# Three loop passes of four chunks written out: an attention of eighteen iterations with no loop

## What was changed

The hardware loop goes. Each engine's program has iterations 1 to 16 written out after -1 and 0, so that every chunk number, wait value, address and batch index is a constant. The helpers that told loop iterations from written-out ones test the iteration's number instead. One wait of SyncE changes its step: in iteration 1, the load of chunk 3 waits for the last "M" step of iteration 0 where the loop's form waited by the formula of an "O" step. The order of the steps and the work of each iteration stay.

```diff
--- before.py
+++ after.py
@@ -157,6 +157,7 @@
 BANKED = {"T", "C", "NM", "Q", "M", "O", "GX", "GC", "R", "E", "DW", "DT", "DG", "DB", "DK", "GY", "TT"}
 SPLIT = {"T", "C", "Q", "E", "DG"}
 WB, SB = 4, 2
+LOADED = CPB * (B - 1)
 
 
 def steps_of(front, core, tail, new=False, table=STEPS, sums=False):
@@ -214,7 +215,7 @@
             return ENDINGS[id(table)][i - NCHUNK + 1]
         if i < 1:
             return STARTS[id(table)][i + 1]
-        return steps_of(i < NCHUNK - 1, i < NCHUNK, True, i < NCHUNK - 2, table, not self.static)
+        return steps_of(i < NCHUNK - 1, i < NCHUNK, True, i < NCHUNK - 2, table, i <= LOADED)
 
     def number(self, what, kinds):
 
@@ -495,22 +496,18 @@
             return i.number(what, BANKED)
 
         def bank_of(i, *what):
-            j = i if i.static else Chunk(0, 1)
-            return wbank[j.number(what, BANKED) % WB]
+            return wbank[i.number(what, BANKED) % WB]
 
         def iterations(eng, iteration):
 
             iteration(Chunk(0, -1))
             iteration(Chunk(0, 0))
-            with eng.Fori(0, B - 1) as b:
-                for c in range(CPB):
-                    iteration(Chunk(b, c + 1))
-            for c in range(CPB):
-                iteration(Chunk(B - 1, c + 1))
+            for n in range(1, NCHUNK + 1):
+                iteration(Chunk((n - 1) // CPB, (n - 1) % CPB + 1))
 
         def has_ln(i):
 
-            return not i.static or i.n + 2 < NCHUNK
+            return i.n + 2 < NCHUNK
 
         class OwnCount:
 
@@ -519,16 +516,8 @@
                 self.per, self.before, self.done, self.base = per, 0, 0, 0
 
             def begin(self, i):
-                if not i.static:
-                    if i.c == 1:
-                        self.before += self.done
-                    else:
-                        assert self.done == self.per, self.done
-                    self.base = (i.n - 1) * self.per + self.before
-                else:
-
-                    self.before += self.done + (self.per * (CPB * (B - 1) - 1) if i.n == NCHUNK - 3 else 0)
-                    self.base = self.before
+                self.before += self.done
+                self.base = self.before
                 self.done = 0
 
             def value(self):
@@ -569,7 +558,7 @@
                     return
                 if g % 2 and not i.is_(-1):
                     wait_alone(sp, "scores_ready", H * i.n + (g + 1) * HG)
-                if g % 2 or i.static:
+                if g % 2 or i.n < 1 or i.n > LOADED:
                     sp.wait_ge(sem("work_used"), use(i, "Q", g) + 1)
                 if g % 2:
                     stack_pair(g // 2)
@@ -597,19 +586,20 @@
                 if i.is_(0):
                     sp.wait_ge(sem("work_used"), use(i.plus(-1), "Q", KT - 1) + 1)
                     stack_pair(1)
-                if not i.static or 1 <= i.n <= NCHUNK - 3:
+                if 1 <= i.n <= NCHUNK - 3:
 
 
                     n = i.plus(2)
-                    wait_alone(sp, "work_used", use(i.plus(-1), "O", TPC - 1) + 1)
+                    last = ("O", TPC - 1) if i.n > 1 else ("M", KT - 1, TPC - 1)
+                    wait_alone(sp, "work_used", use(i.plus(-1), *last) + 1)
                     sp.dma_start(xt[n.slot][:],
                                  xv[bass.ds(n.n, 1), :, :, :].rearrange("a p t d -> p (a t) d"))\
                         .then_inc(sem(f"x_in{n.slot}"), 16)
-                if i.slot == 0 and 0 <= (i.n if i.static else 1) < NCHUNK:
+                if i.slot == 0 and 0 <= i.n < NCHUNK:
 
                     wait_alone(sp, "stack_built", i.batch + 1)
                     load_keys(sp, i.batch + 1, k_next, "keys_in")
-                if not i.static:
+                if 1 <= i.n <= LOADED:
                     load_piece(i)
                 for kind, *at in i.steps():
                     if kind == "Q":
```

## What the kernel has to compute

```python
def reference(x, ctx_512, Wq, bq, Wk, bk, Wv, bv, Wo, bo, gate_w, expert_w):
    # L0_xattn: q of layernorm(x), k and v of the context
    qh = (q @ Wq + bq).reshape(B, LQ, HEADS, D_K).transpose(0, 2, 1, 3)
    kh = (k @ Wk + bk).reshape(B, LKV, HEADS, D_K).transpose(0, 2, 1, 3)
    vh = (v @ Wv + bv).reshape(B, LKV, HEADS, D_K).transpose(0, 2, 1, 3)
    attn = softmax(einsum('bhqd,bhkd->bhqk', qh, kh) / sqrt(D_K))
    concat = einsum('bhqk,bhkd->bhqd', attn, vh).transpose(0, 2, 1, 3).reshape(B, LQ, D_MODEL)
    x = x + concat @ Wo + bo
    # L0_ffn: y = layernorm(x); one expert for each token
    chosen = argmax(einsum('bsh,eh->bse', y, gate_w))
    return x + y + (y @ expert_w[chosen].T)
```

## Where the time went without the edit

| | before |
|---|---|
| median time of 3 runs | 963.38 us (960.46 to 965.33) |
| profiled execution: time, span | 966.26 us, 964.4 us |
| mean granted clock of TensorE | 0.97 |
| busy PE / DVE / ACT / POOL | 907.3 / 770.7 / 556.9 / 523.9 us |
| instructions with a record | 27595 |

### Profiler output for the unedited kernel

One profiled execution on the slowest core, in us unless ns is written; L12 is line 12 of the kernel. 1 busy time (PEld: TensorE's weight loads), 2 busy tenths in 40 slices (PEclk: granted clock), 3 DMA queues, 4 the chain that ended last, 5 costly groups with the idle time before them and its releaser, 6 DMA issues. The chain is left out here.

```text
span 964.4 us, 27595 instructions
## 1 busy us (share of the span) xinstructions
PE 907.3 (94%) x8840; PEld 544.9 (57%) x8841; DVE 770.7 (80%) x1794; ACT 556.9 (58%) x928; POOL 523.9 (54%) x576
## 2 busy tenths in 40 slices
PE   5999999999899999989999999998897999999995
PEld 3457656566565655656565565665653555555552
DVE  8998889989698988969899898887885555555553
ACT  4686867768486686847768677684842111111110
POOL 2426464664546465454554645546452777777774
PEclk8998999999899999989999999999797999999998
DMA  9323142443414344242433524316544555555550
GB/s 314 103 61 101 51 144 62 138 103 99 146 46 136 88 121 130 68 137 58 136 93 105 142 72 115 96 35 194 212 162 117 167 175 170 164 168 168 173 171 18
DMA packets 81960, 119.52 MB, mean 124 GB/s; under 512 B 20465, under 2 KB 45797, under 8 KB 81839
## 3 DMA queue, kind: packets, MB, share of 16 engines
q1 hardware_dynamic: 69359, 83.74, 32.2%
q0 software_dynamic: 11408, 34.17, 9.4%
q10 hardware_dynamic: 1072, 0.02, 0.1%
HBM read 55.24 MB, written 38.13 MB: 97 GB/s over the span
## 5 line engine op out<-in xcount | busy, mean ns | idle before, releaser
L540 POOL TENSOR_TENSOR p_lo<-pf,p_hi 77x512 f16<-77x512 f32 x128 | 147.1, 1154 | 213.4 <-ACT p_hi L1166 213.1
L1165 ACT ACTIVATE pf<-scoresT,exp_scale 77x512 f32<-77x512 f32 x256 | 174.5, 682 | 74.9 <-PE scoresT L892 60.4
L1664 PE MATMUL mo<-e_w,x2T_hi 128*128 x576 | 184.1, 381 | 0.7 <-DVE x2T_lo L1701 0.7
L1166 ACT ACTIVATE p_hi<-scoresT,exp_scale 77x512 f16<-77x512 f32 x256 | 174.8, 683 | 0.0
L1684 ACT ACTIVATE x2T_hi<-mt 128x512 f16<-128x512 f32 x72 | 43.0, 597 | 179.7 <-PE mt L1653 179.7
L1711 DVE SCALAR_TENSOR_TENSOR res<-mo,inv,row 128x512 f32<-128x512 f32 x72 | 54.1, 751 | 90.7 <-PE mo L1664 90.7
L1253 DVE TENSOR_REDUCE negmax<-work 128x4 f32<-128x308 f32 x256 | 112.6, 468 | 0.3 <-PE work L944 0.3
L1664 PE MATMUL mo<-e_w,x2T_lo 128*128 x288 | 109.8, 381 | 0.0
L1635 POOL DMA_INDIRECT out<-res,row x72 | 71.5, 993 | 64.8 <-DVE xn L1696 56.5
L540 DVE TENSOR_TENSOR p_lo<-pf,p_hi 77x512 f16<-77x512 f32 x128 | 98.4, 784 | 9.4 <-ACT p_hi L1166 7.7
L864 PE MATMUL work<-wo_hi,cT_hi 128*128 128x512 f16 x256 | 97.4, 381 | 0.3 <-DVE cT_lo L1231 0.2
(11 more groups left out here) (262 smaller groups left out, 2171.6 us busy)
## 6 DMA issues: line engine op xcount, KB each, us to landing
row<-rows_by_expert SPq DMA_DIRECT2D x72, 257.5 KB
q_st<-q_hi SPq DMA_DIRECT2D x256, 64.0 KB, 2.0
xt<-in_x SPq DMA_DIRECT2D x15, 1024.0 KB, 8.8
q_st<-q_lo SPq DMA_DIRECT2D x128, 64.0 KB, 2.0
ebuf<-in_L_ffn_expert_w SPq DMA_DIRECT2D x14, 512.0 KB, 7.7
er<-in_L_ffn_expert_w SPq DMA_DIRECT2D x7, 1024.0 KB, 14.7
rows_by_expert<-zrow SPq DMA_DIRECT2D x8, 257.5 KB
out<-res,row POOLq DMA_INDIRECT x72, 2.7
```

The costliest lines, as they stand in the source:

```text
L540: return tt.tensor_tensor(pp[1][0:LK, g % 2, j, :], pf[:, j, :], pp[0][0:LK, g % 2, j, :], ALU.subtract)
L1165: nc.scalar.activation(pf[:, j, :], sbank[n % SB][0:LK, :], ACT.Exp, scale=exp_scale[0:LK, :])
L1166: nc.scalar.activation(pp[0][0:LK, g % 2, j, :], sbank[n % SB][0:LK, :], ACT.Exp, scale=exp_scale[0:LK, :]).then_inc(sem("exp_done"), 1)
L1664: ins = nc.tensor.matmul(obank2[u % 2][:, :], x2T[ia][:, u % 2, k, :], w, start=k == 0 and n == 0, stop=k == KT - 1 and n == 2)
```

## Forecast, written ahead of the run

TensorE was taken to bound the attention; two stops (3.9 + 3.7 us) and the slow clock behind them (1.9 + 2.7) summed to 12.2 us, from 963.4 to 951.2; predicted 951.5 us, within 946.5 to 957.5.

## On the chip

| | before | after |
|---|---|---|
| median | 962.68 us (4 runs, 960.46 to 965.33) | 952.10 us (4 runs, 951.00 to 953.55) |
| profiled execution: time, span | 966.26, 964.4 us | 953.55, 951.7 us |
| records | 27595 | 25248 |

A forecast was written before the change was run, and what follows sets the result against it.

The forecast's parts named there:

- The stop itself, 3.9 + 3.7 us: At the loop's two jumps back TensorE stands still, put down to issue; removing the jumps saves 3.9 and 3.7 us.
- The slow clock behind it, 1.9 + 2.7 us: After each stop TensorE's clock stays near half, over 4.0 and 5.6 us; 1.9 and 2.7 us of full-speed time saved.
- Nothing for the register arithmetic: The loop's register arithmetic goes too, but TensorE is busy for nearly all of a straight part, so no gain was given.
- All of it goes through to the end: The expert stage behind the attention starts earlier by as much as is saved, 12.2 us, taking 963.4 us to 951.2.
- the sum of 12.2 us: Total saved in the attention: 3.9 + 3.7 us of stops plus 1.9 + 2.7 us of slow clock.
- All of it on TensorE's path: TensorE bounds the attention, and all 12.2 us saved at the two jumps lie on its path.
- The other side: first passes through long straight code stop TensorE: Twelve written-out iterations each stop TensorE 1.4 us, 16.8 us in all, giving 968 us; given little, slower by over 0.5% 0.03.
- Waits for VectorE that might come back: In the attention, part of the idle may return as waits for vector engines that catch up during stops; smaller gain likelier.

## Afterwards

### Why the prediction was right in its time, and which terms weren't

The main cause of the 10.6 us saved is that two taken jumps back no longer wait for their code. Before, TensorE's branches at 246.0 and 411.8 us took 4130 and 3960 ns, and the one that fell through took 83 ns. When the loop was kept and each jump was announced at the top of the body, the taken ones took 404 and 368 ns, and the attention was 10.7 us ahead by iteration 12. Then a stop turned up at the exit, which the announcement got wrong: 3.4 us of idle time, 6.4 us given back by three iterations, 962.25 us in all. In each of these three stops (two before, one with the announcement) the DMA queue for code moves a block. A cost that moves with the place where the next code is missing is best read as a cost of bringing in code.

The Trainium skill, "Runtime: NRT & Kernel Launch", section "Instruction fetch mechanics", says that code is brought in sequentially ahead of use, and that a taken branch whose target lies outside the current two pages forces a fetch of the target page before execution goes on. The traces agree in kind: 4130 ns for the jump over four iterations, a median of 208 ns for the small loop of the expert stage. The length of the stop, about 4 us on TensorE, is this case's own measurement.

**The stop itself, 3.9 + 3.7 us.** The prediction took it from the idle time put down to issue at the two jumps, in which TensorE waits for no other engine. Right: in the kernel after, TensorE has no such idle time from 60 to 620 us, and the windows of 35 us that showed it 30.89 and 30.93 us busy now show 34.48 and 34.72.

**The slow clock behind it, 1.9 + 2.7 us.** Right in kind, too large. The clock was at half behind both stops (0.53 and 0.52) and is at 1.00 there now. Iterations 5, 6, 9 and 10, the two behind each jump, took 11.1 us less in the kernel after. Without the 7.6 us of idle time that leaves 3.5 us for the clock, the restart and the arithmetic of these four, not 4.6. The sum counted all of a window at half clock as lost. Some 0.4 us of it (0.06 of 4.0 and 0.36 of 5.6 us, in which TensorE wasn't busy) wasn't work at half speed; where the rest of the 1.1 us lies isn't shown.

**Nothing for the register arithmetic.** Too low, and the reason given (TensorE is busy nearly all the time) didn't bear on it: VectorE's arithmetic sets the pace too. With VectorE alone looped and all else on constants, an iteration without a jump took 39.71 us, every fourth 40.13; with both TensorE and VectorE on constants 39.56 and 40.09, in the kernel after as well as with the three other engines looped. That is 0.14 us in three iterations of four and 0.04 in the fourth, an estimate of 1.4 us in twelve. On TensorE the arithmetic shows as idle time of the weight loads, which overlap the matmuls, put down to issue (14.7 us from 60 to 620 us on the costliest line with the batch in a register, 3.1 with constants), but with TensorE alone looped iteration 3, ahead of the first jump, took 39.57 us, as with constants. Written out, but with the batch in a register on every engine, the attention's last iteration came 2.6 us later than with constants (648.2 against 645.6 us), and 1.0 us of that is one wait for a DMA. By medians this kernel took 1.8 us more (953.91 against 952.10), within the two intervals. The rest of the 2.8 us that the iterations without a jump gained isn't isolated.

**All of it goes through to the end.** Not quite in the profiled pair. The attention was 13.9 us ahead at its last iteration and the span 12.7 us shorter. Of the 1.2 us between, 0.5 went at the end of the attention, where the clock was lower at equal busy time (0.94 against 1.00, then 0.89 against 0.91), and 0.7 in the expert stage, without a cause shown. A term too large by 1.1 us and a tail that lost 1.2 us stood against 2.8 us from the iterations without a jump that were left out, and so by luck the sum of 12.2 us came close to the 12.7 us of the profiled pair and to the 10.6 us of the medians.

**All of it on TensorE's path.** True, but TensorE's jumps weren't the only cause, and this was the surprise. With TensorE alone written out, the kernel took 961.22 us, 0.3% less than before, since VectorE stood still for 2.9 us behind its own jump and TensorE waited for it. With VectorE alone looped it took 961.99 us (964.28 before). With TensorE alone looped, 964.60 us (963.46 before). With both written out and ScalarE, GpSimd and SyncE still looped, 953.11 us. The stops of TensorE and VectorE lie largely at the same time, so taking away either gives little and taking away both gives all. The prediction's sum came near only because the change takes away both.

**The other side: first passes through long straight code stop TensorE.** It didn't happen. From 60 to 620 us, through the twelve iterations that were a loop, TensorE had no idle time put down to issue. The page after counts 65 blocks of 16 KB on the code queue where before had 72; so the written-out form brings in no more code than a loop this long did in its three passes:

```profile
q8 instruction: 65, 1.06, 0.5%
```

**Waits for VectorE that might come back.** A little of it did. TensorE's waits that aren't put down to issue came to 5.5 us from 60 to 620 us before and 7.6 us after, all of them now for VectorE and 0.4 us at most each.

### What to carry to other kernels

When a hardware loop's body is long, look at the row of its closing branch on every engine and at the idle time put down to issue behind it; the number of taken jumps times that stop, with the slow clock behind it, is what writing the loop out can give (here 7.6 us of stops in 11.1 us), as long as every engine on the tight path is written out with it. Announcing the jump makes the stop at each taken jump small and adds one at the exit, so with two jumps little was left here (962.25 against 963.46 us, not clear of the noise). Constants in place of register arithmetic are worth a little by themselves, here 0.14 us in most iterations on VectorE.

### What the runs showed of the hardware

- A taken jump back over a body of four iterations stopped TensorE for 3.3 to 4.1 us (3307, 3882, 3960 and 4130 ns), the taken jumps of a small loop 208 ns in the median, and one that fell through 83 ns. With the jump announced, the same taken jumps took 368 and 404 ns.
- On VectorE the branch's own record stays short (63 ns) while the engine stands still for up to 2.9 us behind it. A short branch row is no proof of a cheap jump; the idle time in front of the next instruction is.
- A wrong announcement didn't stop TensorE at the branch (88 ns) but 2 us later, for 3.4 us.
- Behind its own stops of 3.9 and 3.7 us TensorE's granted clock was 0.53 and 0.52. Behind a wait of 2.9 us for VectorE it fell too: 0.91 on the mean from 240 to 260 us, against 0.83 with its own stop. With the jump announced and 1.2 us of idle time it was 1.00 there.
